# Attention inside a cross-attention block: transposes by 32x32 blocks on VectorE in place of transposes on TensorE

### What is the reference?

```python
x = x + xattn(layernorm(x), ctx, ...)      # fake-quantised product of 128x2048 by 2048x2048, per sample
# attention, 32 heads of 64, one shared K and V head, ALiBi bias, causal
q = (h @ Wq).reshape(b, s, 32, 64)         # h = layernorm(x); b = 2, s = 128
kv = h @ Wkv
k, v = kv[..., :64], kv[..., 64:]
scores = einsum('bqhd,bkd->bhqk', q, k) * 64 ** -0.5
scores = where(causal, scores + slope[h] * (kpos - qpos), -inf)
out = einsum('bhqk,bkd->bqhd', softmax(scores), v).reshape(b, s, 2048)
x = x + out @ Wo
x = x + ffn(layernorm(x), qweight, qzeros, scales, bias)   # 4-bit weights, 2048x2048
```

### Which lines change?

Q and the probabilities are no longer transposed on TensorE. VectorE transposes them within blocks of 32x32, Q straight from the PSUM bank. The scores are formed by products over 32 rows, two for each of eight heads, on four row tiles that write four banks; the heads by products over 32 rows into 64 columns, four for each head, on four row tiles and two column tiles. For this K lies in four copies (8 DMAs) and V in sixteen (16 DMAs), the minus scale moves from Q to K, the bias is added for four heads in one instruction with a slope per partition, and GpSimd builds a 128x512 table of key minus query positions later than the 128x128 one of before. The Q banks alternate between two pairs, and the calls of TensorE are reordered. The core of the diff:

```diff
-        Q_BANK = (0, 4)
-        QT_BANK, SCORE_BANK, PROB_BANK, HEADS_BANK = 1, 2, 5, 7
-        O_BANK = ((0, 4), (1, 2), (0, 4), (6, 7))
+        Q_BANK = ((0, 1), (2, 3), (0, 1), (2, 3))
+        KV_BANK = 7
+
+        BLOCK_BANK = 4
+        BLK = 32
+        O_BANK = ((0, 1), (2, 3), (0, 1), (6, 7))
+
+        def heads_at(b):
+
+            return bank[:, BLOCK_BANK:BLOCK_BANK + 4, (2 + b) * P:(3 + b) * P]
...
+            pool.wait_ge(tr_done, 8)
+            link(nc.gpsimd.iota(kq_mask.bitcast(I32).rearrange("p (i k) -> p i k", i=4), pattern=[[-BLK, 4], [1, P]],
+                                base=0, channel_multiplier=-1))
+            link(nc.gpsimd.tensor_copy(kq, kq_mask.bitcast(I32)))
+            for r in range(1, 4):
+                rows = slice(BLK * r, BLK * r + BLK)
+                link(nc.gpsimd.tensor_scalar(kq[rows], kq[rows], 1.0, float(BLK * r), ALU.mult, ALU.add))
+            link(nc.gpsimd.tensor_scalar(kq_mask, kq, 0.0, MASKED, ALU.is_gt, ALU.mult))
+            nc.gpsimd.tensor_tensor(kq, kq, kq_mask, ALU.add).then_inc(kq_set, 1)
...
-            def q_rows(u):
-                n, b = divmod(u, B)
-                if b == 0:
-                    act.wait_ge(q_done, n + 1)
-                else:
-                    act.wait_ge(w_used, USED.index(W_Q + 4 * n + 3) + 1)
-                if u >= 2:
-                    act.wait_ge(qt_done, u - 1)
-                nc.scalar.activation(q_rows_at[u % 2], bank[:, Q_BANK[u % B], :], ACT.Copy,
-                                     scale=-DH ** -0.5).then_inc(q_out, 1)
-
-            def q_t_out(u):
-                act.wait_ge(qt_done, u + 1)
-                if u >= 2:
-                    act.wait_ge(score_done, u - 1)
-                nc.scalar.activation(qt[:, u % B], bank[:, QT_BANK, :].rearrange("p (t m) -> p t m", t=4),
-                                     ACT.Copy).then_inc(qt_out, 1)
...
-            q_rows(0)
             act.wait_ge(kv_out, 1)
-            for a in range(2):
-                act.dma_start(k_t[a * DH:(a + 1) * DH, :], kv_t[0:DH, :]).then_inc(k_dup, 16)
+            for i in range(4):
+                for c in range(2):
+                    act.dma_start(k_rep[BLK * i:BLK * i + BLK, :, c, :],
+                                  kv_t[BLK * c:BLK * c + BLK, :].rearrange("p (b k) -> p b k", b=B)).then_inc(k_dup, 16)
             upper_w(6)
-            q_rows(1)
+            act.wait_ge(v_out, 1)
+            for i in range(4):
+                for j in range(4):
+                    act.dma_start(v_rep[BLK * i:BLK * i + BLK, :, j, :],
+                                  v_rows[BLK * j:BLK * j + BLK]).then_inc(v_dup, 16)
 
             for n in range(1, NCH + 1):
                 ua, ub = 2 * n - 2, 2 * n - 1
-                if n >= 2:
-                    heads_hi(ua - 1)
-                q_t_out(ua)
                 upper_w(4 * n + 3)
-                q_t_out(ub)
                 exps(ua)
                 upper_w(4 * n + 4)
                 exps(ub)
-                probs_t_out(ua)
+                heads_hi(ua)
                 upper_w(4 * n + 5)
-                if n < NCH:
-                    q_rows(2 * n)
-                heads_hi(ua)
-                if n < NCH:
-                    q_rows(2 * n + 1)
-                probs_t_out(ub)
+                heads_hi(ub)
                 if n < NCH:
                     upper_w(4 * n + 6)
                 if n in (2, 3):
                     upper_scales(n - 2)
...
+            def q_blocks(u):
+
+                n, b = divmod(u, B)
+                if b == 0:
+                    dve.wait_ge(q_done, n + 1)
+                else:
+                    dve.wait_ge(w_used, USED.index(W_Q + 4 * n + 3) + 1)
+                if u >= 2:
+                    dve.wait_ge(score_done, u - 1)
+                nc.vector.transpose(qt[:, u % 2, :].rearrange("p (m r q) -> p r m q", m=4, r=4),
+                                    bank[:, Q_BANK[n][b], :].rearrange("p (r m d) -> p r m d", r=4, m=4)
+                                    ).then_inc(qt_set, 1)
+
+            q_blocks(0)
             dve.wait_ge(kv_done, 1)
             dve.wait_ge(masks_set, 1)
 
-            link(nc.vector.tensor_copy(kv_t[:], bank[:, HEADS_BANK, 0:B * P]))
-            nc.vector.tensor_tensor(kv_t[:], bank[:, HEADS_BANK, B * P:2 * B * P], kv_t[:], ALU.add).then_inc(kv_out, 1)
+            link(nc.vector.tensor_scalar(kv_t[:], bank[:, KV_BANK, 0:B * P], kv_scale[:], None, ALU.mult))
+            nc.vector.scalar_tensor_tensor(out=kv_t[:], in0=bank[:, KV_BANK, B * P:2 * B * P], scalar=kv_scale[:],
+                                           in1=kv_t[:], op0=ALU.mult, op1=ALU.add).then_inc(kv_out, 1)
+            q_blocks(1)
...
-                for r in range(2 * PAIRS):
-                    c = slice(r * P, (r + 1) * P)
-                    ins = nc.vector.scalar_tensor_tensor(out=prob[:, c], in0=kq[:], scalar=-sl[2 * PAIRS * g + r],
-                                                         in1=bank[:, SCORE_BANK + r % 2,
-                                                                  r // 2 * P:(r // 2 + 1) * P],
+                for e in range(2):
+                    ins = nc.vector.scalar_tensor_tensor(out=prob[:, e * CH:(e + 1) * CH].rearrange("p (i k) -> p i k", i=4),
+                                                         in0=kq.rearrange("p (i k) -> p i k", i=4),
+                                                         scalar=slope[:, u // B, e:e + 1],
+                                                         in1=bank[:, BLOCK_BANK:BLOCK_BANK + 4, e * P:(e + 1) * P],
                                                          op0=ALU.mult, op1=ALU.add)
                 ins.then_inc(score_out, 1)
...
-            def probs_t_out(u):
-                dve.wait_ge(pt_done, 2 * u + 2)
+            def prob_blocks(u):
+
+                dve.wait_ge(prob_set, u + 1)
                 if u >= 2:
                     dve.wait_ge(av_done, u - 1)
-                nc.vector.tensor_copy(prob_t[:, u % 2, CH:2 * CH], bank[:, PROB_BANK + 1, :]).then_inc(pt_out_dve, 1)
+                nc.vector.transpose(prob_t[:, u % 2, :], prob_slots[u % 3]).then_inc(prob_t_set, 1)
...
                 over_sum(ua)
+                prob_blocks(ua)
                 remainder_w(4 * n + 4)
-                probs_t_out(ua)
                 over_sum(ub)
+                prob_blocks(ub)
+                heads_lo(ua)
                 remainder_w(4 * n + 5)
-                heads_lo(ua)
-                probs_t_out(ub)
+                heads_lo(ub)
+                if n < NCH:
+                    q_blocks(2 * n)
+                    q_blocks(2 * n + 1)
...
-            def q_transposes(u):
-                pe.wait_ge(q_out, u + 1)
+            def scores(u):
+
+
+                b = u % B
+                heads = qt[:, u % B, :].rearrange("p (e c m) -> p e c m", e=2, c=2)
+                pe.wait_ge(qt_set, u + 1)
                 if u == 0:
-                    pe.wait_ge(lo_out, 4 * B)
-                else:
-                    pe.wait_ge(qt_out, u)
-                for t in range(4):
-                    ins = nc.tensor.transpose(bank[:, QT_BANK, t * P:(t + 1) * P],
-                                              q_rows_at[u % 2][:, t * P:(t + 1) * P], ident[:])
-                ins.then_inc(qt_done, 1)
-
-            def scores(u):
-
-                b = u % B
-                pe.wait_ge(qt_out, u + 1)
-                if u == 0:
-                    pe.wait_ge(k_dup, 2 * 16)
+                    pe.wait_ge(v_out, 1)
+                    pe.wait_ge(k_dup, 8 * 16)
                 else:
                     pe.wait_ge(score_out, u)
-                for t in range(PAIRS):
-                    for a in range(2):
-                        d = slice(a * DH, (a + 1) * DH)
-                        ins = mm(bank[:, SCORE_BANK + a, t * P:(t + 1) * P], qt[d, b, t, :],
-                                 k_t[d, b * P:(b + 1) * P], start=True, stop=True)
+                if b == 0 and u > 0:
+                    pe.wait_ge(lo_out, 4 * B + u)
+                for e in range(2):
+                    for c in range(2):
+                        for i in range(4):
+                            rows = slice(BLK * i, BLK * i + BLK)
+                            ins = mm(bank[:, BLOCK_BANK + i, e * P:(e + 1) * P], heads[rows, e, c],
+                                     k_rep[rows, b, c, :], start=c == 0, stop=c == 1)
                 ins.then_inc(score_done, 1)
 
-            def probs_t(u):
-                pe.wait_ge(prob_set, u + 1)
-                if u >= 1:
-                    pe.wait_ge(pt_out_act, u)
-                    pe.wait_ge(pt_out_dve, u)
-                for a in range(2):
-                    for t in range(PAIRS):
-                        h = a * PAIRS + t
-                        ins = nc.tensor.transpose(bank[:, PROB_BANK + a, t * P:(t + 1) * P],
```

(151 more changed lines are left out.)

### What does the profiler show before the change?

One profiled execution on the slowest core, in us unless ns is written; L12 is line 12 of the kernel. 1 busy time (PEld: TensorE's weight loads), 2 busy tenths in 40 slices (PEclk: granted clock), 3 DMA queues, 4 the chain that ended last, 5 costly groups with the idle time before them and its releaser, 6 DMA issues.

```text
span 408.7 us, 4694 instructions
## 1 busy us (share of the span) xinstructions
PE 365.9 (90%) x1814; PEld 267.1 (65%) x1814; DVE 315.2 (77%) x358; ACT 230.7 (56%) x331; POOL 15.3 (4%) x31
## 2 busy tenths in 40 slices
PE   0167777799799999999999999999999999999996
PEld 0112231327687777777777777888888888888884
DVE  1698989887864494593695787997987999999924
ACT  1888988996342595388477565436627733333200
POOL 3000000008000000000002000000000000000000
PEclk9998986999999999999999999999999999999999
DMA  8999999997083394493539630958200030000006
GB/s 334 424 434 428 427 428 425 421 398 289 1 307 115 123 252 143 157 253 107 196 111 252 203 104 1 359 181 290 98 2 0 0 104 0 2 0 2 0 0 205
DMA packets 22114, 77.43 MB, mean 189 GB/s; under 512 B 1387, under 2 KB 1563, under 8 KB 18971
## 3 DMA queue, kind: packets, MB, share of 16 engines
q1 hardware_dynamic: 21924, 77.01, 52.1%
q10 hardware_dynamic: 168, 0.13, 0.1%
HBM read 74.91 MB, written 2.10 MB: 188 GB/s over the span
## 4 chain that ended last, share of the span: by engine, by line
PE 74%; DMA 13%; ACT 5%; DVE 4%; issue 3%; ACTq 0%
PE bank L1190 21%; PE bank L1041 13%; PE bank L1043 13%; PE bank L1042 12%; DMA raw<-in_ctx 11%; ACT q L441 4%; PE bank L1054 2%; PE bank L1128 2%; PE bank L1152 2%; PE bank L1140 2%; DMA prm_row<-in_L_xattn_x_zp 1%; PE bank L1034 1%; PE bank L1064 1%; DVE stats L634 1%; PE bank L1113 1%
## 5 line engine op out<-in xcount | busy, mean ns | idle before, releaser
L465 ACT ACTIVATE w_hi<-raw 128x2048 fp32r<-128x2048 f32 x29 | 55.4, 1912 | 36.0 <-DMA raw<-in_L_attn_Wo 16.3
L664 DVE TENSOR_TENSOR w_lo<-raw,w_hi 128x2048 fp32r<-128x2048 f32 x27 | 61.6, 2285 | 10.6 <-ACT w_hi L465 10.5
L1190 PE MATMUL bank<-w_hi,hd 128*128 128x512 f32 x208 | 53.2, 391 | 0.1
L1002 PE MATMUL bank<-q,at 128*128 128x512 bf16 x128 | 39.0, 435 | 14.6 <-DVE q L720 13.9
L1190 PEld LDWEIGHTS bank<-w_hi,hd 128*128 128x128 f32 x208 | 38.8, 188 | 8.5 <-issue 0.5
L720 DVE TENSOR_SCALAR q<-q 128x2048 bf16<-128x2048 uint8 x32 | 38.4, 1217 | 4.7 <-PE bank L1009 3.4
L1041 PE MATMUL bank<-w_hi,hd 128*128 128x512 f32 x104 | 41.2, 396 | 0.0
L1043 PE MATMUL bank<-w_hi,hd 128*128 128x512 f32 x104 | 40.5, 390 | 0.0
L1042 PE MATMUL bank<-w_lo,hd 128*128 128x512 f32 x104 | 40.5, 389 | 0.0
L1041 PE MATMUL bank<-w_hi,xt 128*128 128x512 f32 x96 | 39.6, 413 | 0.0
L1043 PE MATMUL bank<-w_hi,xt 128*128 128x512 f32 x96 | 37.6, 392 | 0.0
(11 more groups left out here) (159 smaller groups left out, 628.8 us busy)
## 6 DMA issues: line engine op xcount, KB each, us to landing
raw<-in_ctx SPq DMA_DIRECT2D x8, 2048.0 KB, 15.2
raw<-in_L_attn_Wq SPq DMA_DIRECT2D x16, 1024.0 KB, 6.6
ctx_more<-in_ctx SPq DMA_DIRECT2D x7, 2048.0 KB, 15.8
raw<-in_L_attn_Wo SPq DMA_DIRECT2D x13, 1024.0 KB, 5.1
raw_fifth<-in_L_attn_Wo SPq DMA_DIRECT2D x3, 1024.0 KB, 5.2
resid<-in_x SPq DMA_DIRECT2D x2, 1024.0 KB, 12.4
ctx_more<-in_ctx SPq DMA_DIRECT2D x2, 1024.0 KB, 15.2
scale<-in_L_ffn_scales SPq DMA_DIRECT2D x16, 128.0 KB, 6.0
```

Source lines behind the costliest of these rows:

```text
L465: nc.scalar.activation(hi_slots[s], raw_slots[s], ACT.Copy).then_inc(w_hi_set, 1)
L664: nc.vector.tensor_tensor(lo_slots[s], raw_slots[s], hi_slots[s].bitcast(F32), ALU.subtract).then_inc(w_lo_set, 1)
L1002: mm(bank[:, 4 * b + n, :], at[:, k, b * P:(b + 1) * P], q16[:, i % 2, n * CH:(n + 1) * CH], start=start, stop=False)
L1190: return mm(bank[:, 4 * b + n, :], left[:, j, b * P:(b + 1) * P], right[slot_of(W_F + j)][:, n * CH:(n + 1) * CH], start=part == 0 and j = ...
```

### How long did it take before?

| | |
|---|---|
| time, median of three | 410.39 us |
| time of the profiled execution, and its span | 410.53 us, 408.7 us |
| TensorE matmul busy | 365.9 us, 90% |
| VectorE busy | 315.2 us, 77% |
| ScalarE busy | 230.7 us, 56% |
| GpSimd busy | 15.3 us, 4% |
| chain that ended last, share of TensorE | 74% |
| granted TensorE clock, mean | 0.981 |

### What was expected?

TensorE was taken to bound the attention stage and what follows; eight units each 0.5 us shorter gave 4 us, with VectorE's extra work hidden and ScalarE's savings off the chain, hence 406.5 us, range 398 to 417 us.

### Did it help?

Run time stayed within half a per cent, down by 0.43%.

The changed kernel takes 408.8 us (median of seven runs, 407.94 to 409.72), the kernel before on the same chip 410.5 us (410.35 to 411.27). The ratio is 0.9957, with a 95% interval of 0.9943 to 0.997: 1.7 us faster, where 4 us were forecast. The profiled execution took 407.94 us, the fastest of the seven, with a span of 406.1 us.

What follows compares the result with a forecast made beforehand.

Steps and rivals of the forecast that it cites:

- TensorE bounds the attention stage, and what leaves it is won in full: Attention stage: the chain of waits runs unbroken through TensorE's matmuls, so each microsecond between two granules is paid in full.
- Taking the transposes off TensorE saves 1.31 us a unit: Attention on TensorE: Q transposes (0.44 us) and probability transposes (0.87 us) go, 1.31 us a unit, 10.5 us in all.
- The finer products cost 2.9 us a unit, as issuing costs something: Scores and heads on TensorE: records 30 ns apart, scores 1.0 us, heads 1.9 us; a unit 2.9 us, before 3.41 us.
- The rival by which the records do not overlap more on more tiles: TensorE's products: weight loads go one after another, 4.35 us a unit, kernel 418 us; slower as a whole had chance 0.33.
- VectorE's extra work hides: VectorE in attention: about 1.6 us more per group of two units, hidden in idle time of 1.78 to 4.14 us.
- The 24 copies of K and V may stall the first scores once, 0 to 2 us: Start of attention: the small copies of K and V may hold up the first scores once, by 0 to 2 us.
- The sum of 4 us: Whole attention stage: 0.5 us less for each of eight units on TensorE gives 4 us.

Runs made afterwards that it cites:

- the last run: Against the changed kernel: copies of K and V shared between ScalarE's and SyncE's queues, and the first two scores one half granule later; 402.54 us.

### Why was the prediction off: the side was right, the size was not?

**TensorE bounds the attention stage, and what leaves it is won in full.** Right in the steady groups (a group is the attention of two units of eight heads, and there are four): from one group's first scores to the next's it went from 29.58 to 27.14 us. Wrong in the first group, where TensorE waited 5.5 us.

**Taking the transposes off TensorE saves 1.31 us a unit.** Right; these pieces are gone, and nothing else on TensorE replaced them.

**The finer products cost 2.9 us a unit, as issuing costs something.** The two products of a unit, scores and heads, were mis-sized, on the careful side: 32 score records on four row tiles took 1.10 us (16 on two tiles: 1.09 us), and 64 records of the heads on eight tiles 1.14 us (4 long ones: 1.01 us), where 1.9 us were forecast. A unit costs 2.24 us and not 2.9 us, so the four groups could give 9.8 us instead of 4 us. The rival by which the records do not overlap more on more tiles, with 4.35 us a unit and 418 us in all, falls with the same figures. The Trainium skill, "TensorEngine Tiling (Array Packing)", Key Properties, says that different tiles can load weights and multiply in parallel; by that rule the pieces keep their length, and the trace agrees, with 1.10 and 1.14 us.

**VectorE's extra work hides.** Right in the steady groups, where TensorE has no wait. Its transposes cost what was forecast, 1.25 us for 1024 elements and 0.70 us for 512. The sum was slightly off: by its own terms it is 0.9 us a unit and 1.8 us a group, not 1.6 us, and measured it is 2.0 us a group (1.25 + 0.70 - 0.69 for the copy that went - 0.27 saved on the bias, twice). The Trainium skill, "Vector Engine (DVE) Microarchitecture Reference", section 3.8, says that the 32x32 transpose is pipelined to sustain one element per cycle per lane; the trace agrees as far as it takes no longer than arithmetic, with 1.25 us beside 1.24 us for a multiplication of the same shape. In the first group it does not hide fully: with half of the 24 copies issued by SyncE and the first scores placed later, VectorE works 15.5 us without a pause behind the first scores, and TensorE waits 1.8 us.

**The 24 copies of K and V may stall the first scores once, 0 to 2 us.** This is the step that failed. The sum of 4 us put this term at nothing, and its range of 0 to 2 us counted only the landing of K. Measured, the first group lost 7.1 us: TensorE stood still for 5.5 us and lost 1.6 us at half clock. Each copy holds the queue of the engine that issues it for 0.65 us, and ScalarE, which issued all 24, did nothing but these and one split of weights from 127.2 to 143.0 us. Everything of the first group that needs ScalarE (splits of weights, exponentials) came late, and the waits for the transposed probabilities and the remainder of the heads on TensorE, 1.8 and 1.3 us, hang on it (in the run where SyncE issued half of the copies, both are gone). Beside this chain ran the landing of K: 2.4 us of wait, and then 1.6 us lost at half clock. The price could be read in the profile of before, where two copies on this queue took 1.16 us. The Trainium skill, "Perfetto Trace Analysis", DMA Instruction — HWDGE (DVE, Sync), says that the sequencer is free for its next instruction only once the descriptors are generated and its own semaphore increments made; the trace agrees: the split of weights behind the copies starts 0.04 us after the last issue ends.

**The number.** The forecast of 406.5 us came out 2.3 us too low, and it is luck that it is so close, as two errors partly cancel: the shorter attention was worth 9.8 us over the four groups where the sum had 4 us, and the first group lost 7.1 us where the sum had nothing.

**Main cause of the measured outcome.** The attention on TensorE became 2.44 us shorter per group of two units, which is worth 9.8 us over four groups, and the issue of 24 small copies on ScalarE's queue took most of it back in the first group: up to one place in TensorE's program, the end of its work on granule 8 of Wq for sample 0, the changed kernel is 6.0 us later than the one before, and behind it 8.6 us shorter (1.0 us of this is work that only moved ahead of that place). What shows it: with 12 of the 24 copies issued by SyncE, and nothing else changed, the kernel took 403.1 us instead of 408.8 us. With only the V copies moved to SyncE it took 405.6 us, with half of the K copies moved 405.8 us. With the wait for K alone removed, by placing the first scores later, it took 408.8 us, no change, since ScalarE's queue was the longer chain. With half of all copies moved and the first scores later it took 402.5 us. In the profiles of all six changed kernels the stretch behind that place is 241.2 to 241.3 us long, so that they differ ahead of it alone. The last kernel was expected at 399.0 us; of the 3.5 us by which it missed, 1.8 us are the waits for VectorE's chain. Most of the rest seems to be the sum's starting point: the 4.1 us to be saved were read from the profiled execution of the kernel with shared copies, which took 404.5 us, 1.4 us above its median. From 404.5 us, less 4.1 and plus 1.8 us, the sum gives 402.2 us, where the profiled execution took 402.6 us. Why the copies of K took up to 6.8 us to land is open; no run took the load of Wq beside them away.

### What carries over to other kernels?

Count the instructions that issue DMAs as work of the engine that issues them, 0.65 us apiece here, and look at what stands behind them in its queue; spread them over engines that are idle then (half of them moved was worth 5.7 us), or make fewer of them. Small f32 products cut to the row and column tiles of the array cost hardly more than the large ones did here (1.10 us for 1.09 us, 1.14 us for 1.01 us), so transposes that exist only to serve a large product may go to an engine with free time. And when a wait is removed, ask first which other chain ends beside it: a wait of 2.4 us with a half clock behind it was worth nothing here as long as ScalarE's queue ended later.

### What did the runs show of the hardware?

- Records of f32 products on eight tiles (32 rows by 64 columns, 128 columns streamed) follow each other at 18 ns, on four tiles (32 by 128) at 34 ns.
- TensorE's lower clock level (granted clock 0.50) came with each of the five long waits of this stage, of 2.2, 2.4, 3.2, 4.3 and 6.5 us in five kernels. Behind the wait of 2.4 us it was there within 2 us of the restart and cost 1.6 us; in the wait of 6.5 us it was there before the wait ended, and the window of 158 to 159 us still had it, with TensorE at work since 153.05 us. The shorter waits left the clock at 1.00: 1.8 and 1.3 us in the kernel after, 0.5 and 1.3 us in the last run.
- The copies of K, 32 KB each, landed 2.4 to 5.2 us after issue beside a 1 MB load. With half of them on a second queue they landed after 3.4 to 6.8 us, and the last one came in hardly sooner or later: the scores that need them started at 135.6 us with one queue, and at 135.4 and 136.6 us with two (one profile each).
- Most of the small copies held the queue that issued them for 0.59 to 0.79 us. Single ones took longer in all five runs of the experiments: 1.85 us with the copies shared, and 1.42 us with all of them on ScalarE's queue.
